# One VectorE operation for share times value plus input rows, in place of ScalarE's scaling and GpSimd's addition

## The edit

The scaled values `pv` and their buffer go. VectorE multiplies v by the share and adds x in one operation, which stands in its step behind `low_agg` and ahead of the third combine. The order of everything else is kept.

```diff
-            def attend(g):                                   # GpSimd
-                pool.wait_ge(sem("pv_ready"), g.n + 1)
-                pool.wait_ge(sem(f"x_in{g.par}"), (g.half + 1) * 32)
-                wait_from(pool, sem("combined"), (g.n - 2) * 9 + 1)
-                nc.gpsimd.tensor_tensor(x1[g.par][:, :], pv[:, :], xin[g.par][:, :], ALU.add).then_inc(
-                    sem("x1_ready"), 1)
...
-            def scale_v(g):                                  # ScalarE
-                act.wait_ge(sem(f"x_in{g.par}"), (g.half + 1) * 32)
-                wait_from(act, sem("x1_ready"), g.n)
-                nc.scalar.activation(pv[:, :], vin[g.par][:, :], ACT.Copy,
-                                     scale=p_all[:, bass.ds(g.n, 1)]).then_inc(sem("pv_ready"), 1)
...
+            def attend(g):                                   # VectorE
+                dve.wait_ge(sem(f"x_in{g.par}"), (g.half + 1) * 32)
+                wait_from(dve, sem("combined"), (g.n - 2) * 9 + 1)
+                nc.vector.scalar_tensor_tensor(out=x1[g.par][:, :], in0=vin[g.par][:, :],
+                                               scalar=p_all[:, bass.ds(g.n, 1)], in1=xin[g.par][:, :],
+                                               op0=ALU.mult, op1=ALU.add).then_inc(sem("x1_ready"), 1)
...
                 if b1:
                     low_agg(one)
+                if nx2:
+                    attend(g.plus(2))
                 combine(g, 2)
                 if nx2:
                     stats_a(g.plus(2), between=lambda: gate_start(new))
```

More of the change, by code:

```diff
@@ L185, in build @@
         xo = [sb(f"xo{i}", [P, D]) for i in range(2)]
-        pv = sb("pv", [P, D])
         odd = sb("odd", [P, D])
@@ L682, in step @@
                     add_b3(g.plus(-1))
-                if nx2:
-                    attend(g.plus(2))
                 if routed is not None:
@@ L750, in _ @@
             pool.wait_ge(sem("b3_in"), 16)
-            attend(Graph(0, 0, 0))
             norm_rstd(pool, LNA, "c", 0)
-            attend(Graph(1, 0, 1))
             norm_rstd(pool, LNA, "c", 1)
@@ L957, in step @@
                 keep_gwT(g)
-                if nx2:
-                    scale_v(g.plus(2))
                 if b2:
@@ L1043, in _ @@
             act.wait_ge(sem("p_ready"), 1)
-            scale_v(Graph(0, 0, 0))
             both(Graph(B - 2, B // 2 - 1, 0))
-            scale_v(Graph(1, 0, 1))
             both(Graph(B - 1, B // 2 - 1, 1))
@@ L1592, in _ @@
             both(Graph(B - 2, B // 2 - 1, 0), ahead=1)
+            dve.wait_ge(sem("p_ready"), 1)
+            attend(Graph(0, 0, 0))
             stats_a(Graph(0, 0, 0))
@@ L1602, in _ @@
             low_a(Graph(0, 0, 0))
+            attend(Graph(1, 0, 1))
             stats_a(Graph(1, 0, 1))
@@ L1620, in _ @@
             step(Graph(5, 2, 1), routed=True, turned=second_shares)
+            dve.wait_ge(sem("p_ready"), 2)
             pairs_of_graphs(dve, step_routed, 6, BEFORE - 4)
```

## The computation

```python
x = x + _L0_gnn_ref(_layernorm(x), adj, nodemask, Wqk, Wv)   # softmax(w, axis=1)[:, :, None] * v, added to x
x = x + _L0_ffn_ref(_layernorm(x), W_gate, ...)              # 8 experts, weighted by the gate
x = x + _L1_gnn_ref(_layernorm(x), adj, W1, b1, ...)         # three graph convolutions
x = x + _L1_ffn_ref(_layernorm(x), expert_weights, ...)      # tokens routed to 2 of 8 experts
```

## Baseline

| | before |
|---|---|
| time, median of 3 runs (lowest to highest) | 1102.23 us (1101.54 to 1106.23) |
| the profiled execution: its time / its span | 1103.35 us / 1101.6 us |
| TensorE (PE) busy | 1070.5 us, 97% |
| VectorE (DVE) busy | 877.0 us, 80% |
| ScalarE (ACT) busy | 556.7 us, 51% |
| GpSimd (POOL) busy | 619.3 us, 56% |
| the scaling on ScalarE, 128x256, 64 times | median 532 ns |
| the addition on GpSimd, 128x256, 64 times | median 730 ns |
| the chain that ended last | PE 76%, DVE 10%, POOL 5%, issue 5%, ACT 2% |

### Profiler output for the unedited kernel

The page is one execution under the profiler, slowest core; times in us unless marked ns, Lnnn a source line. Parts: engine busy times, 40 slices in busy tenths (PEclk is TensorE's granted clock), DMA queues, the critical chain, the costliest instruction groups (busy, mean ns, idle before and its releaser), DMA issues.

```text
span 1101.6 us, 27264 instructions
## 1 busy us (share of the span) xinstructions
PE 1070.5 (97%) x6943; PEld 949.4 (86%) x6943; DVE 877.0 (80%) x2589; ACT 556.7 (51%) x1573; POOL 619.3 (56%) x951
## 2 busy tenths in 40 slices
PE   7999998999999989999999999999999999999997
PEld 5667776888888879999999998888888888888886
DVE  4887778888888865887777866888888888888884
ACT  4766662433434357777777663434334333343332
POOL 3563333566666565777777653556556556555442
PEclk9999999999999989999999999999999999999999
DMA  6767764221221326777777731212212222222100
GB/s 178 244 207 218 237 193 132 65 71 63 79 74 57 108 80 204 239 218 250 232 232 241 234 107 45 62 62 79 72 62 79 69 67 74 69 67 74 55 22 22
DMA packets 134536, 136.04 MB, mean 123 GB/s; under 512 B 16492, under 2 KB 120392, under 8 KB 134472
## 3 DMA queue, kind: packets, MB, share of 16 engines
q1 hardware_dynamic: 125624, 126.06, 36.8%
q0 software_dynamic: 3072, 8.39, 2.2%
q10 hardware_dynamic: 5776, 0.83, 0.5%
HBM read 97.10 MB, written 38.14 MB: 123 GB/s over the span
## 4 chain that ended last, share of the span: by engine, by line
PE 76%; DVE 10%; POOL 5%; issue 5%; ACT 2%; DMA 1%; POOLq 0%; DVEq 0%; SPq 0%; ACTq 0%
PE bank L88 20%; PE bank L90 20%; PE bank L89 20%; PE bank L1814 8%; POOL rstd L361 2%; PE bank L1829 2%; DVE msplit L1559 2%; DVE stats L348 1%; PE bank L1759 1%; PE bank L1770 1%; DVE msplit L1566 1%; POOL veps L358 1%; DVE xn L368 1%; DVE mxn L368 1%; PE bank L1797 1%
## 5 line engine op out<-in xcount | busy, mean ns | idle before, releaser
L88 PE MATMUL bank<-wsplit,xT_lo 128*128 128x512 f32 x512 | 207.9, 406 | 0.9 <-ACT my L1025 0.9
L89 PE MATMUL bank<-wsplit,xT_hi 128*128 128x512 f32 x512 | 202.4, 395 | 0.0
L90 PE MATMUL bank<-wsplit,xT_hi 128*128 128x512 f32 x512 | 202.3, 395 | 0.0
L1456 DVE SCALAR_TENSOR_TENSOR even<-bank,gw,even 128x256 f32<-128x256 f32 x320 | 153.1, 478 | 26.6 <-PE bank L90 22.7
L657 POOL TENSOR_TENSOR aT_lo<-aT,aT_hi 128x256 fp32r<-128x256 f32 x126 | 93.9, 745 | 139.1 <-ACT aT L932 137.9
L740 POOL TENSOR_TENSOR h_lo<-hf,h_hi 128x512 fp32r<-128x512 f32 (+1 forms) x92 | 140.9, 1554 | 20.8 <-ACT hf L1019 20.3
L927 ACT CAST aT_hi<-bank 128x256 fp32r<-128x256 f32 x190 | 71.2, 375 | 128.8 <-PE bank L1814 126.7
L90 PEld LDWEIGHTS bank<-wsplit,xT_hi 128*128 128x128 f32 x512 | 96.1, 188 | 23.0
L88 PE MATMUL bank<-mT,msplit 128*128 128x256 f32 (+1 forms) x368 | 104.4, 284 | 5.4 <-issue 3.5
L88 PE MATMUL bank<-gnn_hi,aT_lo 128*128 128x256 f32 x384 | 108.0, 281 | 0.9 <-DVE aT_lo L1397 0.9
L943 ACT ACTIVATE hid<-bank 128x256 f32<-128x256 f32 x128 | 47.9, 375 | 119.5 <-PE bank L90 119.5
(11 more groups left out here) (218 smaller groups left out, 3195.6 us busy)
## 6 DMA issues: line engine op xcount, KB each, us to landing
wraw<-in_L_ffn_w_dram SPq DMA_DIRECT2D x92, 512.0 KB, 4.8
kept<-st SPq DMA_DIRECT2D x64, 192.0 KB, 2.1
xa<-in_x_dram SPq DMA_DIRECT2D x64, 128.0 KB, 2.2
vin<-kept SPq DMA_DIRECT2D x64, 128.0 KB, 2.1
xin<-in_x_dram SPq DMA_DIRECT2D x64, 128.0 KB, 2.2
out_dram<-xo SPq DMA_DIRECT2D x64, 128.0 KB
routed_x<-zeros SPq DMA_DIRECT2D x22, 256.0 KB, 2.4
adjin<-in_adj_dram SPq DMA_DIRECT2D x64, 64.0 KB, 2.1
```

What stands on the lines that cost most here:

```text
L88: pe.matmul(out, lhs_lo, rhs_hi, start=first, stop=False)
L89: pe.matmul(out, lhs_hi, rhs_lo, start=False, stop=False)
L90: return pe.matmul(out, lhs_hi, rhs_hi, start=False, stop=last)
L1456: nc.vector.scalar_tensor_tensor(out=dst[:, :], in0=bank[EXPERT_BANK[c]][:, h * D:(h + 1) * D], scalar=gw[g.par][:, e:e + 1], in1=start[:, ...
```

## Expected

The prediction took TensorE to bound the kernel where the change acts. It added about 2 us, for VectorE work left over in 16 pairs, to 1102.2 us and forecast 1104 us, between 1101 and 1109.5 us.

## On the chip

Change in run time: +0.43%.

| | before | changed |
|---|---|---|
| time, median of 4 runs (lowest to highest) | 1102.91 us (1101.54 to 1106.23) | 1108.51 us (1107.43 to 1109.52) |
| the profiled execution: its time / its span | 1103.35 us / 1101.6 us | 1108.9 us / 1107.1 us |
| mean granted clock of TensorE, profiled execution | 0.997 | 0.990 |

The ratio is 1.0043, 95% interval 1.0025 to 1.0061. The changed kernel is 5.6 us slower by these runs.

A forecast was written before the change was run, and what follows sets the result against it.

The forecast's parts named there:

- TensorE bounds the kernel: In a 20 us stretch of the steps TensorE is busy for all 20.00 us, VectorE for 17.16 us.
- what ScalarE and GpSimd save is worth nothing to the end: In each step both lose one operation, but wait for most of it and don't release TensorE: worth nothing by itself.
- The new operation costs VectorE about 0.40 us: Ahead of the third combine: 0.40 us a step, 0.80 us a pair, some 0.6 to 0.7 us into idle time.
- the way to slower: Run-time scalar adds 0.25 us issue; 16 pairs run over by up to 0.6 us each: about 1111 us; slower 0.24.
- TensorE notices a lag of VectorE where it takes the second norm: Norm ends 907.01, aggregation begins 907.26 us; a VectorE lag of 0.4 us there stalls TensorE about 0.15 us.
- The 16 pairs that also sum routed rows run over: In these pairs 0.1 to 0.2 us of VectorE's added work is left over, 2 to 3 us in all.
- The sum of 2 us: Over the whole kernel, the change adds about 2 us to 1102.2 us.
- The range of 1101 to 1109.5 us: Whole kernel's time, forecast 1104 us; chances 0.05 faster, 0.71 the same, 0.24 slower.

## Looking back

### Why the prediction was right, and where its reasons were not

The main cause of the measured 5.6 us is in two halves. About 2.8 us is the change itself: with TensorE's clock held by products in the waits of the tail, the changed kernel took 1105.12 us and the kernel before 1102.35 us. The rest is TensorE's clock in the tail after the last step: in the profile of the changed kernel it fell to 0.50 near 1092 us and the tail took 28.1 us in place of 24.5 us; in another profile of the same kernel, whose clock held, it took 24.5 us. That fall doesn't need the change, for the kernel before has it too: in 23 runs it took 1102.0 to 1103.6 us in the eight with a mean clock of 0.997 or 0.998, and 1105.7 to 1109.4 us in the ten with 0.990 to 0.992; in 35 runs on another chip it took 1100.9 to 1103.9 us in the nine at 0.997 or 0.998, and 1103.4 to 1106.7 us in the four at 0.990 to 0.992. Whether the change makes it more frequent is not shown. All of the first four runs of the changed kernel were at 0.990 to 0.992. In 12 more runs of it, the distance to the kernel before was 3.2 us (ratio 1.0027, 1.0013 to 1.0041).

- TensorE bounds the kernel, and what ScalarE and GpSimd save is worth nothing to the end: right. ScalarE was busy 26.3 us less and GpSimd 44.1 us less, and none of the steps became shorter by it.
- The new operation costs VectorE about 0.40 us, most of it in idle time ahead of the third combine: right. The combine began 0.39 us after it in one step of a pair, in the other VectorE's wait of 0.52 us for TensorE was gone, and over eight steps (22 to 30) TensorE took 88.16 us in place of 88.17 us.
- A scalar chosen at run time costs 0.25 us of issue each time, the way to slower: it did not come. The 64 operations had 0.0 us of idle time ahead of them.
- TensorE notices a lag of VectorE where it takes the second norm: right, but not where it was looked for. In the steady steps the norm still ended 0.24 us ahead of TensorE's aggregation; in one of the first steps TensorE waited 0.28 us for it.
- The 16 pairs that also sum routed rows run over by 0.1 to 0.2 us each, 2 to 3 us in all: this step failed. VectorE was late by 0.21 us in the middle of a pair, as forecast, but had made it up at the pair's end (20.50 us in place of 20.49 us), and TensorE lost almost nothing. From step 31 to 57 a pair lost 0.02 us (0.25 us over 13 pairs), one step ahead of them (30 to 31) lost 0.27 us, some 0.5 us in all; with the late graphs alone moved to VectorE they lost nothing. What brings the 0.02 us and the 0.27 us in one program and not in the other is not shown.
- The sum of 2 us was near the 2.8 us paid at a held clock, but for other reasons: the prediction looked for the price in the steps that repeat, and most of it is paid in places that occur once. The first three steps lost 0.92 us: in one of them VectorE has a setup copy and no wait to give, so the new operation made it 0.39 us late; and this put its merge of the experts, an addition, onto a subtraction of GpSimd that had begun 0.09 us earlier, so that the merge took 0.93 us in place of 0.42 us. TensorE waited 0.28 us each for the gate weights and the norm. The stretch of the tiles lost 0.8 us in the profiled pair and 1.2 us by the means of four profiles each (266.8 and 268.0 us, ranges of 1.5 and 1.3 us), of which 0.7 us, those up to the first product with the first tile's hidden layer, are clear of the scatter: where the first tile waits for VectorE, the wait was 2.17 us in place of 1.95 us, and TensorE's clock fell 13.0 to 13.8 us after the start of that stretch, at work, in place of 20.5 to 21.2 us. What ties the earlier fall to the longer wait is not shown. With scaling and addition left on ScalarE and GpSimd ahead of the tiles, both losses were gone: 27.48 us for the first three steps, and 30.25 us in place of 31.08 us up to that product.
- The range of 1101 to 1109.5 us held 1108.5 us, in part by luck: the term that carried the time to its upper part, the clock of the tail, was not in the sum. The profile before showed a clock of 0.9 or more in all of the last slices, and one profile says nothing on how the clock of another run will be.

### What to carry to other kernels

An operation moved to an engine with idle time in the steady steps costs what it costs where that engine has none: here the first steps, and the change from the steps to the tiles. Look at those one by one before adding up the steady ones. Where TensorE waits often near the end, as here, a few runs can differ by several us through its clock alone; compare the mean granted clock of the runs before explaining a difference of 0.5%, and fill the waits with products to measure the change by itself. Even then take many runs: at a held clock those of one kernel still spread over 4 us here.

### What the runs showed of the hardware

- The granted clock of TensorE fell to 0.50 in a tail whose single waits were at most 1.54 us, after TensorE had been busy for 0.48 of 2.00 us and 1.31 of 2.00 us, and this differs from run to run of one program: mean clocks from 0.990 to 0.998 in 58 runs of the kernel before, about 4 us in time (medians of 1102.4 us at 0.997 and more, 1106.3 us at 0.992 and less). Products in the waits held it in 34 of 35 runs of three kernels (0.997 or 0.998; one run showed 0.995 and took 1106.76 us), with a gain of 1.3 us for the kernel before (1103.62 to 1102.35 us) and some 2 us for the changed one (1107.44 to 1105.12 us, on two chips; ratios to the kernel before beside them 1.0027 and 1.0010). The Trainium skill, "TensorE: Matmul & The Clock Gate", part 1 on the HAM clock gate, says that the monitor's window runs freely and does not start anew with a kernel, so that the moment of a change depends on the run; that one program's clock fell in some runs and held in others agrees, but no run here shows the window itself.
- VectorE's addition of two 128x256 operands took 0.93 us in place of 0.42 us when GpSimd's subtraction (0.74 us) had begun 0.09 us before it; it ended 0.28 us after GpSimd's. All four profiles with the new operation in these steps show it (0.93 to 0.94 us). In the four without, VectorE began first, by 0.30 to 0.32 us, and both took their usual times (0.42 and 0.74 us). The Trainium skill, "SBUF — State Buffer", section "SBUF: two separate sides", says that an operation of VectorE with two inputs in SBUF and one of GpSimd that reads SBUF lock a shared port, and the later one waits for all of the other; by that rule the addition would end some 0.4 us after GpSimd's at most (an estimate from its own 0.42 us), and the trace agrees. That GpSimd, where it came second, waited for the last 0.1 us of VectorE's addition does not show in its 0.74 us. An operation added to VectorE can so cost more than its own time: 0.39 us of delay put a later one behind GpSimd's, which took another 0.51 us.
- The three-operand operation of VectorE with a scalar chosen at run time took 465 to 478 ns at its 64 places, and no issue time showed ahead of it.
